# One attention term moved from a TensorE product into ScalarE's bias, and VectorE's second norm regrouped

**Profiler page.** One profiled execution on the slowest core, in us unless ns is written; L12 is line 12 of the kernel. 1 busy time (PEld: TensorE's weight loads), 2 busy tenths in 40 slices (PEclk: granted clock), 3 DMA queues, 4 the chain that ended last, 5 costly groups with the idle time before them and its releaser, 6 DMA issues.

```text
span 129.4 us, 3227 instructions
## 1 busy us (share of the span) xinstructions
PE 118.0 (91%) x822; PEld 97.3 (75%) x832; DVE 107.8 (83%) x630; ACT 96.5 (75%) x332; POOL 85.4 (66%) x189
## 2 busy tenths in 40 slices
PE   6988999999999999999999999999999999997700
PEld 2456878889888888888888888888898879465300
DVE  2524384979999999999999999999999998977951
ACT  4123568898989898989898998989898978876300
POOL 6213834556688888686868686868686868596491
PEclk9999999999999999999999999999999999999995
DMA  3999999999916260202020202020202020202203
GB/s 83 300 320 378 413 409 410 408 403 406 298 35 176 75 192 10 86 0 81 5 81 0 86 0 81 3 86 0 81 3 86 3 81 3 81 0 86 81 3 124
DMA packets 8103, 17.65 MB, mean 136 GB/s; under 512 B 796, under 2 KB 2940, under 8 KB 8084
## 3 DMA queue, kind: packets, MB, share of 16 engines
q1 hardware_dynamic: 6532, 13.14, 27.9%
q0 software_dynamic: 1440, 4.19, 10.4%
q10 hardware_dynamic: 112, 0.10, 0.4%
HBM read 13.24 MB, written 4.19 MB: 135 GB/s over the span
## 4 chain that ended last, share of the span: by engine, by line
PE 84%; ACT 6%; POOL 3%; DVE 3%; issue 2%; POOLq 0%; ACTq 0%
PE ps_hg L322 22%; PE ps_w L400 11%; PE ps_m L390 11%; PE ps_o L343 11%; PE ps_t L368 6%; PE ps_hg L326 5%; PE ps_t L374 5%; PE ps_m L304 4%; PE ps_o L383 3%; ACT e_sb L461 2%; PE ps_o L381 2%; PE ps_o L379 2%; POOL out_sb L721 1%; POOL rstd L743 1%; ACT wh_sb L502 1%
## 5 line engine op out<-in xcount | busy, mean ns | idle before, releaser
L322 PE MATMUL ps_hg<-whg,x_sb 128*128 128x256 f32 x128 | 33.0, 380 | 0.6 <-DVE vals_sb L540 0.6
L721 POOL TENSOR_SCALAR out_sb<-z_sb,neg,rstd 128x128 f32<-128x128 f32 x63 | 27.6, 446 | 3.4 <-POOL rstd L743 3.4
L758 POOL TENSOR_TENSOR rstd<-arg,neg_half 128x4 f32<-128x4 f32 (+1 forms) x17 | 19.1, 1122 | 12.9 <-DVE arg L586 12.8
L461 ACT ACTIVATE e_sb<-minus_sb,negmax 128x128 f32<-128x128 f32 x64 | 24.9, 408 | 0.6 <-DVE negmax L608 0.6
L322 PEld LDWEIGHTS ps_hg<-whg,x_sb 128*128 128x128 f32 x128 | 22.1, 192 | 2.7 <-issue 0.9
L502 ACT ACTIVATE wh_sb<-ps_w,rstd 128x130 f32<-128x130 f32 x64 | 18.5, 370 | 7.5 <-POOL rstd L758 6.3
L743 POOL TENSOR_TENSOR rstd<-arg,neg_half 128x4 f32<-128x4 f32 (+1 forms) x17 | 16.6, 975 | 6.7 <-DVE arg L635 6.6
L454 ACT ACTIVATE gate_sb<-ps_hg 128x256 f32<-128x256 f32 x32 | 12.1, 383 | 9.6 <-PE ps_hg L326 9.3
L390 PE MATMUL ps_m<-wh_sb,eT_sb 128*128 128x128 f32 x128 | 18.1, 283 | 0.8 <-ACT eT_sb L474 0.8
L343 PEld LDWEIGHTS ps_o<-vals_sb,adj_f 128*128 128x128 f32 x128 | 16.9, 192 | 2.4
L617 DVE SCALAR_TENSOR_TENSOR z_sb<-y_sb,y_scale,ps_m 128x128 f32<-128x128 f32 x64 | 18.0, 341 | 0.5 <-issue 0.5
(11 more groups left out here) (78 smaller groups left out, 202.3 us busy)
## 6 DMA issues: line engine op xcount, KB each, us to landing
x_sb<-x_both SPq DMA_DIRECT2D x14, 512.0 KB, 15.5
out<-out_sb SPq DMA_DIRECT2D x15, 256.0 KB, 2.0
adj_f<-adj POOLq DMA_DIRECT2D x6, 512.0 KB, 7.4
x_sb<-x_both SPq DMA_DIRECT2D x3, 256.0 KB, 7.8
adj_f<-adj POOLq DMA_DIRECT2D x2, 256.0 KB, 7.0
adj_f<-adj POOLq DMA_DIRECT2D x1, 384.0 KB, 4.0
att_in<-att_weights SPq DMA_DIRECT2D x1, 257.0 KB, 5.5
x_sb<-x_both SPq DMA_DIRECT2D x2, 128.0 KB, 4.2
```

Of the source, the lines that this page charges most:

```text
L322: nc.tensor.matmul(ps_hg[p][:, i, :], x_sb[:, a.first + 2 * p + i, 1, :], whg[:, :], start=(i == 0), stop=False)
L461: last = nc.scalar.activation(e_sb[:, d.half, i, :], minus_sb[:, d.half, i, :], ACT.Exp, bias=negmax[:, d.half, i:i + 1], scale=-1.0, accu ...
L721: last = nc.gpsimd.tensor_scalar(out_sb[:, e.ring, i, :], z_sb[:, e.half, i, :], neg2[:, e.half, i:i + 1], rstd2[:, e.half, i:i + 1], ALU. ...
L758: nc.gpsimd.tensor_tensor(rstd1[:, b.ring, 0:b.n], arg1[:, b.half, 0:b.n], neg_half[:, 0:b.n], ALU.pow)\
```

**Timings so far.**

| quantity | before |
|---|---|
| median of the timed runs | 130.77 us |
| the profiled execution | 131.29 us, span 129.4 us |
| TensorE busy | 118.0 us, 91% of the span |
| VectorE busy | 107.8 us, 83% |
| ScalarE busy | 96.5 us, 75% |
| GpSimd busy | 85.4 us, 66% |
| chain that ended last | TensorE 84%, ScalarE 6%, GpSimd 3%, VectorE 3% |
| start of the scaled copies (L502) in two successive rounds | 70.34 and 76.80 us |
| mean of `steep_sb` (L487), four and two graphs in one instruction | 597 and 386 ns |
| mean of the scaled copy (L502), 128x130 | 370 ns |

**Reference program.**

```python
def reference(x, adj, ...):                      # x [64, 128, 128], adj [64, 128, 128]
    x = layernorm(x + relational_conv(x, adj))   # gated messages, summed over neighbours, relu
    Wh = x @ W.T
    ei, ej = Wh @ a1, Wh @ a2
    e = ei[:, :, None] + ej[:, None, :]
    e = where(e > 0, e, 0.2 * e)
    e = where(adj == 0, -inf, e)
    h = softmax(e, axis=-1) @ Wh
    return layernorm(x + h)
```

**Change tried.** The logits in PSUM no longer hold the term that is constant in a row (`ei`). ScalarE adds it, times 4, as a per-partition bias inside the positive part, and so works graph by graph; outside the positive part the term is left out, as softmax takes no notice of a constant in a row. The selector table and the split of the terms into three bf16 parts are half as large. VectorE counts the second norm graph by graph, no longer forms `safesum` and `eps2`, and issues `arg2` and `neg2` one round later, behind the next `y_sb`. GpSimd forms `safesum` and its square.

```diff
# TensorE
-  nc.tensor.matmul(logit_ps[:, 0:c.n], rows_sb[:, c.half, :], sel[:, 0, 0:c.n], start=False, stop=False)
   for i in range(c.n):
-      last = nc.tensor.matmul(logit_ps[:, i, :], sel[:, 1, i, :], rows_sb[:, c.half, :],
+      last = nc.tensor.matmul(logit_ps[:, i, :], sel[:, i, :], rows_sb[:, c.half, :],
                               start=False, stop=(i == c.n - 1))
...
# ScalarE
-  nc.scalar.activation(steep_sb[:, c.half, 0:c.n], logit_ps[:, 0:c.n], ACT.Relu, scale=1.0 / SLOPE - 1.0)\
-      .then_inc(s["steep_ready"], 1)
+  for i in range(c.n):
+      last = nc.scalar.activation(steep_sb[:, c.half, i, :], logit_ps[:, i, :], ACT.Relu, scale=STEEP,
+                                  bias=wh_sb[:, c.ring, i, D:D + 1])
+  last.then_inc(s["steep_ready"], 1)
...
# VectorE, behind y_sb of b
+  if e.live:
+      dve.wait_ge(s["square_ready"], e.done)
...
+      dve.wait_ge(s["mv2_ready"], e.done)
+      nc.vector.scalar_tensor_tensor(arg2[:, e.half, 0:e.n], square[:, e.half, 0:e.n], EPS,
+                                     mv2[:, e.half, 0:e.n, 1], ALU.mult, ALU.add).then_inc(s["arg2_ready"], 1)
+      nc.vector.tensor_scalar(neg2[:, e.half, 0:e.n], mv2[:, e.half, 0:e.n, 0], -1.0, None, ALU.mult)\
+          .then_inc(s["neg2_ready"], 1)
...
-  nc.vector.tensor_scalar(safesum[...], rowsum[...], 0.5, None, ALU.max)
-  nc.vector.tensor_tensor(y_scale[...], safesum[...], rstd1[...], ALU.mult)
+  nc.vector.scalar_tensor_tensor(y_scale[...], rowsum[...], LEAST, rstd1[...], ALU.max, ALU.mult)
-  nc.vector.scalar_tensor_tensor(eps2[...], safesum[...], EPS, safesum[...], ALU.mult, ALU.mult)
...
# VectorE, second norm of d: z_sb of every graph counted by itself, then
   for i in range(d.n):
-      last = nc.vector.bn_stats(stats2[:, d.half, i, :], z_sb[:, d.half, i, :])
-  last.then_inc(s["stats2_ready"], 1)
-  dve.wait_ge(s["stats2_ready"], d.done)
+      dve.wait_ge(s["z_ready"], d.counted + (i + 1))
+      nc.vector.bn_stats(stats2[:, d.half, i, :], z_sb[:, d.half, i, :]).then_inc(s["stats2_ready"], 1)
   for i in range(d.n):
+      dve.wait_ge(s["stats2_ready"], d.counted + (i + 1))
       last = nc.vector.bn_aggr(mv2[:, d.half, i, :], stats2[:, d.half, i, :])
   last.then_inc(s["mv2_ready"], 1)
-  dve.wait_ge(s["mv2_ready"], d.done)
-  nc.vector.tensor_tensor(arg2[...], mv2[..., 1], eps2[...], ALU.add)
-  nc.vector.tensor_scalar(neg2[...], mv2[..., 0], -1.0, None, ALU.mult)
...
# GpSimd, behind rstd1 of b
+  if d.live:
+      pool.wait_ge(s["e_ready"], d.done)
+      nc.gpsimd.tensor_scalar(safesum[...], rowsum[...], LEAST, 1.0, ALU.max, ALU.mult)
+      pool.wait_ge(s["safesum_ready"], d.done)
+      nc.gpsimd.tensor_tensor(square[...], safesum[...], safesum[...], ALU.mult)
```

More of the change, by code:

```diff
@@ L23 @@
 SLOPE = 0.2
+STEEP = 1.0 / SLOPE - 1.0
 MASKED = -2.0 ** 120
 FLOOR = -1e30
+LEAST = 0.5
 WARM_PRODUCTS = (10, 3, 6)
@@ L28 @@
 PARTS = 3
-TERMS = PARTS * G * 2
+TERMS = PARTS * G
 class Group:
@@ L53, in __init__ @@
             self.graphs = slice(self.first, self.first + self.n)
+            self.counted = again * G + B if self.again else self.first
             self.halves = self.n // 2
@@ L68, in wait_reuse @@
         old = e.back(n)
-        engine.wait_ge(semaphore, old.done if count == "done" else old.done1)
+        counts = {"done": old.done, "done1": old.done1, "all_graphs": old.first + old.n}
+        engine.wait_ge(semaphore, counts[count])
 def main_pass(body, after=None):
@@ L118, in gnn_kernel @@
         parts_sb = sb("parts_sb", [N, 2, 128], BF16)
-        rest_sb = sb("rest_sb", [N, 2, G, 2])
+        rest_sb = sb("rest_sb", [N, 2, G])
         rows_sb = sb("rows_sb", [128, 2, N], BF16)
@@ L131, in gnn_kernel @@
         mv2 = sb("mv2", [N, 2, G, 2])
-        eps2 = sb("eps2", [N, 2, G])
+        square = sb("square", [N, 2, G])
         arg2 = sb("arg2", [N, 2, G])
@@ L146, in gnn_kernel @@
         masked_ident = sb("masked_ident", [128, 128], BF16)
-        sel_f = sb("sel_f", [TERMS, 2, G, N])
-        sel = sb("sel", [128, 2, G, N], BF16)
+        sel_f = sb("sel_f", [TERMS, G, N])
+        sel = sb("sel", [128, G, N], BF16)
         ones_f = sb("ones_f", [128, 1])
@@ L152, in gnn_kernel @@
         zeros_f = sb("zeros_f", [128, 128])
-        zero_cols = sb("zero_cols", [N, G, 2])
+        zero_cols = sb("zero_cols", [N, G])
         neg_one = sb("neg_one", [N, 1])
@@ L212, in gnn_kernel @@
                  "parts_ready rows_ready rows_copied logit_ready steep_ready "
-                 "minus_ready e_ready eT_ready eT_copied m_ready safesum_ready y_scale_ready eps2_ready "
+                 "minus_ready e_ready eT_ready eT_copied m_ready safesum_ready y_scale_ready square_ready "
                  "z_ready stats2_ready mv2_ready arg2_ready neg2_ready rstd2_ready out_ready out_rest_ready")
@@ L255, in _ @@
             load(0, second, s_x_rows[1])
-            sp.dma_start(sel_f[:, :, :, :], selectors.rearrange("r (c b n) -> r c b n", c=2, b=G)).then_inc(s_w3, 16)
+            sp.dma_start(sel_f[:, :, :], selectors.rearrange("r (b n) -> r b n", b=G)).then_inc(s_w3, 16)
             for g in range(2, GROUPS):
@@ L387, in body @@
                     pe.wait_ge(s["eT_copied"], d.done)
-                    wait_reuse(pe, s["z_ready"], d, 1)
+                    wait_reuse(pe, s["z_ready"], d, 1, "all_graphs")
                     for i in range(d.n):
@@ L495, in body @@
                     act.wait_ge(s_acols, 1)
-                    nc.scalar.copy(w1u_raw[:, D:D + 2], ps_m[:, 0, 0:2]).then_inc(s_raw, 1)
+                    nc.scalar.mul(w1u_raw[:, D:D + 1], ps_m[:, 0, 0:1], STEEP)
+                    nc.scalar.copy(w1u_raw[:, D + 1:D + 2], ps_m[:, 0, 1:2]).then_inc(s_raw, 1)
                 if b.live:
@@ L521, in _ @@
             nc.vector.memset(neg_one[:, :], -1.0).then_inc(s_const, 1)
-            nc.vector.memset(sel[:, :, :, :], 0.0).then_inc(s_sel_zero, 1)
+            nc.vector.memset(sel[:, :, :], 0.0).then_inc(s_sel_zero, 1)
             dve.wait_ge(s_w1, 16)
@@ L557, in body @@
                                                    ALU.max, ALU.add).then_inc(s["y_ready"], 1)
+                if e.live:
+                    dve.wait_ge(s["square_ready"], e.done)
+                    wait_reuse(dve, s["rstd2_ready"], e, 2)
+                    if e.again:
+                        dve.wait_ge(s_flag, 4)
+                    dve.wait_ge(s["mv2_ready"], e.done)
[3 more added lines that the diff above has]
+                        .then_inc(s["neg2_ready"], 1)
                 if a.live:
@@ L566, in body @@
                     values(a, 1)
[L567 to L570, removed]
                 if b.live:
@@ L578, in body @@
                 if d.live:
-                    dve.wait_ge(s["safesum_ready"], d.done)
+                    if d.again:
+                        dve.wait_ge(s_flag, 4)
+                    dve.wait_ge(s["e_ready"], d.done)
                     dve.wait_ge(s["rstd1_ready"], d.done)
-                    nc.vector.tensor_tensor(y_scale[:, d.half, 0:d.n], safesum[:, d.half, 0:d.n], rstd1[:, d.ring, 0:d.n],
-                                            ALU.mult).then_inc(s["y_scale_ready"], 1)
+                    nc.vector.scalar_tensor_tensor(y_scale[:, d.half, 0:d.n], rowsum[:, d.half, 0:d.n], LEAST,
+                                                   rstd1[:, d.ring, 0:d.n], ALU.max, ALU.mult).then_inc(s["y_scale_ready"], 1)
                 if b.live:
@@ L591, in body @@
                         .then_inc(s["one_ready"], 1)
[L592 to L595, removed]
                 if a.live:
@@ L616, in body @@
                     for i in range(d.n):
[L617 to L622, removed]
-                    for i in range(d.n):
-                        last = nc.vector.bn_stats(stats2[:, d.half, i, :], z_sb[:, d.half, i, :])
-                    last.then_inc(s["stats2_ready"], 1)
-                    if d.again:
-                        dve.wait_ge(s_flag, 4)
-                    dve.wait_ge(s["stats2_ready"], d.done)
+                        nc.vector.scalar_tensor_tensor(z_sb[:, d.half, i, :], y_sb[:, d.ring, i, :],
+                                                       y_scale[:, d.half, i:i + 1], ps_m[:, i, :],
+                                                       ALU.mult, ALU.add).then_inc(s["z_ready"], 1)
+                    for i in range(d.n):
+                        dve.wait_ge(s["z_ready"], d.counted + (i + 1))
+                        nc.vector.bn_stats(stats2[:, d.half, i, :], z_sb[:, d.half, i, :]).then_inc(s["stats2_ready"], 1)
                     for i in range(d.n):
+                        if d.again:
+                            dve.wait_ge(s_flag, 4)
+                        dve.wait_ge(s["stats2_ready"], d.counted + (i + 1))
                         last = nc.vector.bn_aggr(mv2[:, d.half, i, :], stats2[:, d.half, i, :])
                     last.then_inc(s["mv2_ready"], 1)
-                    dve.wait_ge(s["mv2_ready"], d.done)
```

(24 more changed lines are left out.)

**Forecast.** TensorE and VectorE bound the 6.46 us round before; ScalarE would bind after, at about 6.3 us. Saving 0.16 us in some 14 rounds gives 2.3 us, from 130.77 to 128.5 us, range 126.8 to 130.6.

**Effect.** New time over old: 0.9914, so faster.

The changed kernel takes 129.91 us (median of 20 runs, 129.16 to 130.99) against 131.09 us of the kernel before (20 runs). The ratio is 0.9914, 95% interval 0.9896 to 0.9932: 0.9% faster, 1.18 us. The forecast was 128.5 us with a range of 126.8 to 130.6, from 130.77 us: a gain of 2.3 us. The time lies in the range, but the gain is half of the forecast.

A forecast was written before the change was run, and what follows sets the result against it.

The forecast's parts named there:

- these two engines bind together: Steady rounds before the change: TensorE busy 6.95 us of 7.00 and VectorE 6.90, together setting the 6.46 us round.
- about 6.3 us: Forecast length of a full round after the change, 0.16 us saved in each of some 14 rounds.
- ScalarE binding: In the steady round, four positive parts add up to 0.5 us; ScalarE's 5.8 us without gaps becomes 6.1 to 6.3.
- TensorE's 6.25: TensorE's round after losing one product: the next starts 0.21 us behind it, so 6.46 falls to about 6.25 us.
- GpSimd's two new small steps fit into its idle time: GpSimd's added work for the second norm was claimed to fit into idle time; no cost in us was given.
- little at head and tail: Outside some 14 full rounds, at the kernel's start and end, little was expected beside the 2.3 us saved.
- VectorE's joints: Drains between VectorE's residual, statistics and aggregates: about 0.1 us lost at each of three joints, helping its round to about 6.0.
- the later positive part delays VectorE's row maximum: In the round, this delay, passed through the first norm to GpSimd's root and the scaled copies, leaves ScalarE some waiting; unsized.

**Why the prediction was wrong in its size.**

**The main cause of the gain.** Two engines bound the round of 6.48 us together, and each part of the change lifts one of them. With the TensorE product taken out alone (one positive part for the group, `ei` left out of it), the rounds took 6.46 us: VectorE held them, for between 56 and 96 us the trace lists no wait of VectorE and six of TensorE, 1.4 us in all. With VectorE's norm regrouped alone, they took 6.49 us: TensorE held them, and VectorE waited for its messages 16 times, not 4. With both, they take 6.33 us. As whole kernels the product alone was 0.6% faster, by one round near the end and not by the steady ones; the whole attention part, with the split positive part, was 0.75% slower, the norm part alone 0.3% slower, and the whole change 0.9% faster. The prediction said that these two engines bind together, and that held. Its round of "about 6.3 us" held as well.

**Which engine binds then.** The prediction had ScalarE binding, because its positive part becomes four instructions. The cost was sized rightly (0.60 us before, 1.16 us after), ScalarE's idle time went as said (6.90 of 7.00 us busy), and TensorE now waits for ScalarE's exponentials, 0.16 us in one of the steady rounds. But TensorE's own round lies right below: with one positive part in place of four, the round was 6.29 instead of 6.33 us, so the split adds only 0.04 us to a steady round. Each of the four parts takes 385 ns, and they start 258 ns apart, so that neighbours overlap by 127 ns. The Trainium skill, page "ScalarE: Activation LUTs", section "What ACT_TABLE_LOAD costs", gives an activation with a pointer as bias about 280 ns plus 0.833 ns a column; for 128 columns that is an estimate of 387 ns, and the trace agrees with its 385 ns. The same section of the Trainium skill has neighbours overlap by about 93 ns; here the trace shows 127 ns, and the measurement decides.

The split does cost more where something else is tight. With one positive part in place of four (`ei` left out of it) the changed kernel took 128.48 us against 129.91, so the split costs about 1.35 us by their ratios; the forecast had 0.05 us a round for it (6.3 against TensorE's 6.25), about 0.7 us. In the traces 0.8 us of the cost lies in the eleven middle rounds, half of it in the two that GpSimd slows, and 0.3 us at the end. With VectorE unrelieved, the split makes VectorE wait a tenth of a microsecond a round for the positive part (rounds of 6.57 against 6.46 us): that is why the attention part alone made the kernel slower.

**The step that failed: "GpSimd's two new small steps fit into its idle time", and with it "little at head and tail".** The steps are a maximum and a square for the second norm. By their sum they fit, as GpSimd is 71% of the span busy. By GpSimd's order they do not, in two places. First, in two of the rounds in which GpSimd still issues loads of the adjacency (0.65 us each), the steps and the issue come ahead of GpSimd's split of the attention terms into bf16 parts, and TensorE waits for the parts; these rounds took 6.54 and 6.49 us. With the issue moved behind the split they took 6.36 and 6.32 us, and the eleven middle rounds (groups 3 to 14) 0.35 us less; the times of the two kernels (129.24 and 129.91 us) do not tell them apart, the rounds do. Nor were they as slow with one positive part in place of four (6.28 and 6.35 us), though TensorE waited for the parts there too, 1.0 us in all between 30 and 50 us: it takes the late GpSimd and the longer ScalarE together. Second, at the end the two steps stand in GpSimd's last chain: from its last reciprocal root but one to the last it took 2.91 us before and 3.43 us after. With the steps of the last group moved ahead of the root it took 2.92 us, and the kernel 129.03 us.

**The sum.** Forecast: 14 rounds at 0.16 us, 2.3 us, "with little at head and tail". Measured in the traces: 1.13 us in eleven rounds, 0.5 us in the three ahead and the two behind them, and 0.6 us lost at the end; the medians say 1.18 us. The 0.35 and the 0.5 us that GpSimd's order costs are most of the missing 1.1 us; the 0.35 us are also part of what the split costs, as it takes both. Of the rest, the nine other middle rounds gained 0.14 us on average and not 0.16. A kernel with both moves was not run.

**VectorE's joints.** VectorE was to lose 0.1 us at each of three joints, and did: from the residual to the statistics it went from 1.15 to 1.04 us, from these to the aggregates from 0.90 to 0.78, and from the aggregates to the next instruction from 0.41 to 0.28. The prediction also said that the later positive part delays VectorE's row maximum: it starts 0.54 us behind the mask in a steady round, and 0.34 us with one positive part. VectorE waited for the positive part 8 times and 5.0 us in all, 3 times and 1.8 us before, and 3 times and 2.9 us with the change but one positive part. The waits before and after:

```profile
ACT gate_sb L454 <- PE ps_hg L326: 9.3, 14, 2.0
...
ACT wh_sb L502 <- POOL rstd L758: 6.3, 15, 0.7
...
DVE minus_sb L608 <- ACT steep_sb L487: 1.8, 3, 0.8
```

```profile
ACT gate_sb L457 <- PE ps_hg L330: 5.6, 5, 1.6
DVE minus_sb L618 <- ACT steep_sb L491: 5.0, 8, 1.5
...
ACT wh_sb L508 <- POOL rstd L757: 1.6, 3, 0.6
...
PEld ps_t L372 <- ACT e_sb L464: 1.4, 7, 0.3
```

ScalarE's waits shrink, and waits for ScalarE grow: part of the idle time moved to its consumers.

**What to carry to other kernels.**

Where two engines are busy for almost the whole of the same round, as here with 6.95 and 6.90 us of 7.00, relief of one alone gave the steady rounds nothing (6.46 and 6.49 us for 6.48), and with ScalarE's split it lost; price a change that relieves both as one, and ask what the third engine's work then delays. Work moved to an engine with idle time has to be placed in that idle time: look at what stands behind it in the engine's own order, in the rounds with extra duties and in the last round above all. An engine's busy share does not tell that; its timeline does.

**What the runs showed of the hardware that was not expected.**

An issue of a load from GpSimd's stream held GpSimd for 0.65 us, as long as three of its small steps of 0.20 us, while the transfer itself landed about 7.4 us after its issue and did not by itself slow these rounds (6.36 us with the same transfer and another place of the issue). The Trainium skill, page "Perfetto Trace Analysis", section "DMA Instruction — SWDGE (GPSIMD)", says that such a slice ends when the descriptors have been written and not when the data have moved; the trace agrees, 0.65 us against 7.4 us.

The opening is the least steady part: the first scaled copies start between 12.98 and 14.29 us in the eight traces. A single pair of spans (2.1 us apart here, the medians 1.18 us) is no measure of a change of this size.
